# Splitting and spreading row maxima in an attention kernel: upper half words in place of casts, and one ScalarE copy in place of two VectorE copies

**Profiler page.** One profiled execution on the slowest core, in us unless ns is written; L12 is line 12 of the kernel. 1 busy time (PEld: TensorE's weight loads), 2 busy tenths in 40 slices (PEclk: granted clock), 3 DMA queues, 4 the chain that ended last, 5 costly groups with the idle time before them and its releaser, 6 DMA issues. The chain is left out here.

```text
span 1336.8 us, 32834 instructions
## 1 busy us (share of the span) xinstructions
PE 1095.4 (82%) x9894; PEld 774.9 (58%) x9895; DVE 1033.5 (77%) x2469; ACT 567.6 (42%) x1025; POOL 489.0 (37%) x603
## 2 busy tenths in 40 slices
PE   3778888989888788888888753599999999999970
PEld 2445656666655555565655432467777777777750
DVE  1669999998987898899898775377778777777754
ACT  1334555555544555666565530122223232232224
POOL 1224344334423434545443466022323223223224
PEclk7779999999999899999998875799999999999995
DMA  8477866786648488689778657662222222222227
GB/s 194 115 164 172 183 143 180 170 205 125 177 85 202 98 223 219 165 252 249 172 212 235 180 189 256 252 225 46 43 43 44 43 43 41 43 44 42 43 32 256
DMA packets 153668, 194.00 MB, mean 145 GB/s; under 512 B 30636, under 2 KB 133948, under 8 KB 149323
## 3 DMA queue, kind: packets, MB, share of 16 engines
q1 hardware_dynamic: 139144, 174.67, 50.1%
q0 software_dynamic: 13296, 17.83, 7.8%
q10 hardware_dynamic: 1152, 0.53, 0.2%
HBM read 122.63 MB, written 66.16 MB: 141 GB/s over the span
## 5 line engine op out<-in xcount | busy, mean ns | idle before, releaser
L1401 PE MATMUL HB<-xhi,W 128*128 128x128 f16 x2272 | 292.0, 221 | 21.5 <-issue 14.8
L1401 PEld LDWEIGHTS HB<-xhi,W 128*128 x2272 | 201.5, 98 | 66.9 <-issue 48.3
L1606 POOL DMA_INDIRECT d_sums<-ysc,tok x71 | 111.0, 1563 | 320.2 <-ACT ysc L1467 193.3
L1401 PE MATMUL HB<-xlo,W 128*128 128x128 f16 x1136 | 224.4, 220 | 0.0
L837 DVE TENSOR_REDUCE mneg<-SA 128x4 f32<-128x1024 f32 x128 | 156.5, 1223 | 46.5 <-PE SA L689 44.4
L1117 ACT ACTIVATE PT<-SB 128x1024 f32<-128x1024 f32 x128 | 131.1, 1024 | 141.4 <-PE SB L737 139.5
L1523 DVE SCALAR_TENSOR_TENSOR hlo<-HB,hhi 128x512 f16<-128x512 f32 x142 | 98.2, 691 | 55.4 <-ACT hhi L1459 51.6
L1401 PEld LDWEIGHTS HB<-xlo,W 128*128 x1136 | 111.7, 98 | 49.6
L1459 ACT ACTIVATE hhi<-HB 128x512 f16<-128x512 f32 x142 | 84.2, 593 | 116.6 <-DVE HB L1515 116.5
L1467 ACT ACTIVATE ysc<-yb,wv 128x256 f32<-128x256 f32 x71 | 36.1, 508 | 192.6 <-DVE yb L1547 187.4
L1515 DVE SCALAR_TENSOR_TENSOR HB<-HB,SC,b1c 128x512 f32<-128x512 f32 x142 | 107.0, 753 | 13.3 <-PE HB L1401 7.4
(11 more groups left out here) (207 smaller groups left out, 2438.8 us busy)
## 6 DMA issues: line engine op xcount, KB each, us to landing
wst<-in_w SPq DMA_DIRECT2D x32, 1024.0 KB, 10.1
d_w<-w SPq DMA_DIRECT2D x16, 1024.0 KB, 7.9
W<-d_w SPq DMA_DIRECT2D x16, 1024.0 KB, 7.2
k_stack<-d_k SPq DMA_DIRECT2D x96, 128.0 KB
XB<-d_rows SPq DMA_DIRECT2D x65, 130.0 KB
d_q<-q_part SPq DMA_DIRECT2D x16, 384.0 KB, 5.8
d_k<-k_part SPq DMA_DIRECT2D x16, 384.0 KB, 2.7
q_stack<-d_q SPq DMA_DIRECT2D x16, 384.0 KB, 4.6
```

The costliest lines, as they stand in the source:

```text
L1401: mm = pe.matmul(out, w.rearrange("p e n -> p (e n)"), x[n % 2][:, k, :], start=(k == 0 and half == 0 and x is xhi), stop=(k == KT - 1 and ...
L1606: pool.indirect_dma_start(YS, bass.IndirectOffsetOnAxis(ap=tok[n % 6][:, 0:1], axis=0), ysc[n % 2][:, :], None, compute_op=ALU.add).then_i ...
```

**Old kernel.**

| what | value |
|---|---|
| time, median of 3 runs (lowest to highest) | 1343.54 us (1339.74 to 1343.96) |
| profiled execution: its time, its span | 1338.73 us, 1336.8 us |
| mean granted TensorE clock | 0.932 |
| busy over the span: PE, DVE, ACT, POOL | 1095.4, 1033.5, 567.6, 489.0 us |

**Computes.**

```
scores = einsum('bqhd,bkhd->bhqk', q, k) / sqrt(16) + bias     # 16 heads of 16 columns
attn   = softmax(scores)
out    = einsum('bhqk,bkhd->bhqd', attn, v) @ Wo + bo
x      = layernorm(x + out)
# the same with keys and values of the context and a mask, then
x      = layernorm(x + sum over 2 chosen experts of relu(x w1 + b1) w2 + b2)
```

**Patch.** The negated maxima go into the first of three float32 slots of a new tile `peaks`, which has two copies used in turn by even and odd units; `tops` is a view of the upper 16 bits of each float32, read as bf16. The first part is the upper half of the maximum; the second is the upper half of the maximum less the first part; the third is the upper half of what is left. TensorE turns the view. The turned parts are read from PSUM by ScalarE, at the head of a unit, and written to four heads in one instruction. The other lines of the diff are in the kernel's code above.

```diff
+    peaks = sb("peaks", [P, 2, QT, AUX])
+    tops = peaks[...].bitcast(BF16).rearrange("p s t (c w) -> p s t c w", w=2)[:, :, :, :, 1]
 maxima (TensorE)
-            last(pe, u, i, 2, "mcopy")
+            last(pe, u, i, 2, "aux")
-                mm = pe.transpose(MT[0:AUX, t * P:(t + 1) * P], MTp[:, t, 0:AUX], identb[:, :])
+                mm = pe.transpose(MT[0:AUX, t * P:(t + 1) * P], tops[:, (u - 1) % 2, t, :], identb[:, :])
 top (VectorE)
+            if half == 0:
+                last(dve, u, i, 2, "MT")
-                dve.tensor_reduce(mneg[:, :, 2 * half:2 * half + 2]...
+                dve.tensor_reduce(peaks[:, u % 2, :, 3 + 2 * half:5 + 2 * half]...
 spread_and_divide (VectorE), now divide
-                dve.tensor_copy(mts[0:AUX, :], MT[0:AUX, 0:L]).then_inc(sem(f"mcopy{c}"), 1)
-                dve.tensor_copy(stack[q][PROD:PROD + AUX, GH * g:GH * g + GH, :],
-                                mts[0:AUX, :].unsqueeze(1).to_broadcast([AUX, GH, L])
-                                ).then_inc(sem(f"aux{c}"), 1)
 split_maxima (VectorE)
-                chain.put(dve.tensor_copy(p0, mneg[:, :, :]))
-                chain.put(dve.tensor_tensor(mr[:, :, :], mneg[:, :, :], p0, ALU.subtract))
+                chain.put(dve.tensor_tensor(whole[1], whole[0], top[0], ALU.subtract))
             gap(u, 0, i)
-                chain(dve.tensor_copy(p1, mr[:, :, :]))
-                dve.tensor_tensor(p2, mr[:, :, :], p1, ALU.subtract).then_inc(sem(f"mparts{c}"), 1)
+                dve.tensor_tensor(whole[2], whole[1], top[1], ALU.subtract).then_inc(sem(f"mparts{c}"), 1)
 ScalarE
+        def spread(u, i):
+            mine, b, g = group(u, i, 1)
+            if not on(b):
+                return
+            c, q = ("", "q") if mine else ("c", "cq")
+            wait(act, f"MT{c}", NG * b + g + 1)
+            act.activation(stack[q][PROD:PROD + AUX, GH * g:GH * g + GH, :],
+                           MT[0:AUX, 0:L].unsqueeze(1).to_broadcast([AUX, GH, L]), ACT.Copy
+                           ).then_inc(sem(f"aux{c}"), 1)
         def step(i, mode):
             for u in range(2 * NG):
+                spread(u, i)
                 gap(u, 0, i)
```

More of the change, by code:

```diff
@@ L296, in attention @@
     PT = sb("PT", [P, 2, GH, 2, L])
[L297 to L300, removed]
+    peaks = sb("peaks", [P, 2, QT, AUX])
+    tops = peaks[:, :, :, :].bitcast(BF16).rearrange("p s t (c w) -> p s t c w", w=2)[:, :, :, :, 1]
     avs = sb("avs", [P, L])
@@ L813, in _ @@
             dve.tensor_scalar(cols[:, n, :], cols[:, n, :], SQ, None, ALU.mult).then_inc(sem("cols"), 1)
-        dve.memset(MTp[:, :, :], 1.0)
+        dve.memset(peaks[:, :, :, :], 1.0)
         dve.wait_ge(sem("ld_const"), 16)
@@ L834, in top @@
                 return
+            if half == 0:
+                last(dve, u, i, 2, "MT")
             if mine:
                 wait(dve, "S", 2 * (NG * b + g) + half + 1)
-                dve.tensor_reduce(mneg[:, :, 2 * half:2 * half + 2].rearrange("p t j -> p j t"),
+                dve.tensor_reduce(peaks[:, u % 2, :, 3 + 2 * half:5 + 2 * half].rearrange("p t j -> p j t"),
                                   SA[:, :, :].rearrange("p j (t n) -> p j t n", n=L),
@@ L841, in top, with divide @@
                 wait(dve, "Sc", NG * b + g + 1)
-                dve.tensor_reduce(mneg[:, :, :].rearrange("p t j -> p j t"),
+                dve.tensor_reduce(peaks[:, u % 2, :, 3:3 + GH].rearrange("p t j -> p j t"),
                                   SA[:, :, 0:4 * LC].rearrange("p a (c n) -> p a c n", n=LC),
                                   AX.X, ALU.max, negate=True).then_inc(sem("maxc"), 1)
-        def spread_and_divide(u, i):
-            mine, b, g = group(u, i, 1)
+        def divide(u, i):
             mine3, b3, g3 = group(u, i, 3)
-            c, q = ("", "q") if mine else ("c", "cq")
             c3 = "" if mine3 else "c"
-            if on(b):
-                wait(dve, f"MT{c}", NG * b + g + 1)
-                dve.tensor_copy(mts[0:AUX, :], MT[0:AUX, 0:L]).then_inc(sem(f"mcopy{c}"), 1)
             turned = AV[:, 0:QT * P].rearrange("p (t j c) -> p t j c", t=QT, c=2 * HD)
@@ L859, in spread_and_divide @@
                 chain.put(dve.reciprocal(rc[:, :, :], turned[:, :, :, HD]))
-            if on(b):
-                wait(dve, f"mcopy{c}", NG * b + g + 1)
-                dve.tensor_copy(stack[q][PROD:PROD + AUX, GH * g:GH * g + GH, :],
-                                mts[0:AUX, :].unsqueeze(1).to_broadcast([AUX, GH, L])
-                                ).then_inc(sem(f"aux{c}"), 1)
             if on(b3):
@@ L879, in split_maxima @@
             c = "" if mine else "c"
-            p0, p1, p2 = (MTp[:, :, 3 + GH * a:3 + GH * (a + 1)] for a in range(PARTS))
+            whole = [peaks[:, u % 2, :, 3 + GH * a:3 + GH * (a + 1)] for a in range(PARTS)]
+            top = [tops[:, u % 2, :, 3 + GH * a:3 + GH * (a + 1)] for a in range(PARTS)]
             if on(b):
                 wait(dve, f"max{c}", (2 if mine else 1) * (NG * b + g + 1))
-                chain.put(dve.tensor_copy(p0, mneg[:, :, :]))
-            if on(b):
-                chain.wait()
-                chain.put(dve.tensor_tensor(mr[:, :, :], mneg[:, :, :], p0, ALU.subtract))
+                chain.put(dve.tensor_tensor(whole[1], whole[0], top[0], ALU.subtract))
             gap(u, 0, i)
@@ L1029, in step @@
                     top(u, 0, i)
-                    spread_and_divide(u, i)
+                    divide(u, i)
                 else:
-                    spread_and_divide(u, i)
+                    divide(u, i)
                     top(u, 0, i)
@@ L1044, in step @@
                     routes(u, i)
-        iterations(step, dve, chain, 8 * 3 + 8)
+        iterations(step, dve, chain, 8 * 2)
         block_table(dve, chain, sem, rt, cmp[:, :, :])
```

**Predicted.** In the attention stage VectorE was taken as busiest, TensorE close behind with little idle time to give; somewhat over half of 43 us of waits, scaled to 27 us, gave 1343.5 - 27 = 1317 us, range 1284 to 1350.

**Effect.** Slower: a run takes 2.0% more time than it did.

The changed kernel takes 1369.74 us (median; 1365.32 to 1371.02) against 1342.17 us of the kernel before, run beside it: a ratio of 1.0201, 95% interval 1.0186 to 1.0216. It is slower by 27.6 us, where 27 us less was forecast. The profiled execution took 1375.91 us, 6 us above the median, at a mean granted clock of 0.905 where the other executions had 0.910 to 0.915, so its trace shows somewhat more of the lower clock than the median execution had.

What follows compares the result with a forecast made beforehand.

Steps and rivals of the forecast that it cites:

- VectorE loses 1.26 us per group, ScalarE gains 1.02: Attention stage, 109 groups in 620 us: VectorE sheds 137 us of work, ScalarE takes on about 111 us.
- somewhat over half of TensorE's waits for the copied maxima: Attention stage: of TensorE's 43 us per 620 waiting for copied maxima, somewhat over half returns, about 27 us stage-wide.
- the copy at ScalarE mostly hides: Attention stage: two or three other items in TensorE's queue before the maxima's user mostly cover ScalarE's copy; no separate size.
- the copy comes late where ScalarE still has its exponential and projections to do: Attention stage: exception to the hiding, where ScalarE still has work of the step before; no size given.
- The way to the other side that was named: From step 9 on, 60 groups' score matmuls wait some 0.6 us longer: +36 us, 1379 at worst; slower given 0.18.
- The 176.4 and 170.7 us: Attention stage: busy times of VectorE and TensorE per 200 us, which the prediction assigned to the table's third stretch.
- half of 36 us on top of 1343.5: Slower case from step 9 on with half the 36 us delay, which the prediction put at 1355 us.

**Why the prediction was wrong.**

The change moved the copying of the turned maxima from two VectorE instructions to one ScalarE instruction, and shortened the split from four VectorE instructions to two. The forecast was 1317 us; measured were 1369.74 us.

A step of this kernel has eight units, one for each group of four heads. In each unit TensorE turns the maxima of a group, and the second score matmuls of that group wait for their copy to the query stack. "The sixth unit" is the first in which these matmuls are those of cross-attention. Times "in 14 steps" are cut from the traces at the turnings.

- **VectorE loses 1.26 us per group, ScalarE gains 1.02: right.** Over 128 groups VectorE lost 163 us (1.27 each) and ScalarE gained 133 (1.04); the new copy took 1012 ns.
- **Not VectorE's busy time comes back, but somewhat over half of TensorE's waits for the copied maxima: right in kind, for seven units of eight.** Between 100 and 720 us these waits, outside the sixth unit, fell from about 37 to about 17 us. The seven units became 25.5 us shorter in 14 steps; with the split alone, and the copies left on VectorE, they were already 16.6 us shorter. VectorE's freed time turned into waiting: its row maxima waited 74.5 us for TensorE's scores between 100 and 720 us, 14.3 before.
- **"TensorE's queue puts two or three other items between the turned maxima and their user, so the copy at ScalarE mostly hides": this step failed.** In the sixth unit of every step there are two items, but short ones and no projection: one further turning and eight score matmuls, done 1.1 us after the turning of the maxima started. The copy was done only 3.2 us after it: at the moment when the maxima were turned, ScalarE still had 1.9 us of an exponential, the context keys' eviction and the copy of their first part ahead of it. TensorE idled 2.2 to 2.8 us, once per step in all 14, where it had idled 0.4 us before, and that unit lost 53.9 us in 14 steps. The prediction did say that the copy comes late where ScalarE still has its exponential and projections to do, but gave that no price of its own in the sum.
- **The clock wasn't in the sum.** Behind that idle time the granted clock fell from 1.00 to about 0.5, that is from 2.4 to 1.2 GHz, in 12 of the 14 steps, and the matmuls that followed took nearly twice as long; the value projection averaged 532 ns for 392. With 16 useless matmuls put into that idle time the kernel took 1346.56 us, 23 less, and the sixth unit lost 25.8 us in place of 53.9. The Trainium skill's page "TensorE: Matmul & The Clock Gate" (Part 1) has it that "the default state is throttled, and activity releases the throttle"; the trace agrees, since added activity alone kept the clock up.
- **The way to the other side that was named, every group delayed by some 0.6 us from step 9 on because ScalarE also halves weights there, was the right engine with the wrong place.** In the sixth unit the eight steps that halve no weights lost 3.6 us each, and the six that do lost 4.2: the halving added about 0.6 us, but in one unit of eight and on top of a loss that was there without it.
- **Two slips of the prediction change nothing in its sum.** The 176.4 and 170.7 us are those of the stretch from 300 to 500 us (the third stretch has 180.8 and 173.7), and half of 36 us on top of 1343.5 is 1361.5 and not 1355 us.

The main cause is the place of the new copy in ScalarE's queue in one unit of each step: that unit lost 53.9 us in 14 steps, where the other seven together gained 25.5. With the copy moved ahead of the eviction and the part copy in that unit alone, the same work took 1329.76 us, 40 us less and faster than before the change (ratio 0.9904, 0.9876 to 0.9931), and the unit's 14 steps 81.0 us in place of 125.2. With the split kept and the copies left on VectorE it took 1317.55 us (0.9805, 0.9768 to 0.9841); that this is the time forecast for the whole change is chance. So the split is worth 24 us, ScalarE's copy costs 52 us on top of it, and 40 of those go by the order. Of the other 12, the traces show 6.6 in 14 steps: the reordered sixth unit, where the copy still stands behind an exponential, is 11.5 us longer than with VectorE's copies (81.0 against 69.5), and the other seven are 4.8 us shorter. Where the rest lies was not followed.

The Trainium skill's page "Perfetto Trace Analysis" (Optimizing Scalar/DVE Operations) says that with VectorE saturated, offloading some of its work to ScalarE "may make sense". Here VectorE was busy for 181 of 200 us before the change, and the offload as placed lost 52 us against leaving the copies on VectorE, and 12 us in the better order: what decided was less the load than what stood ahead in the queue.

**What to carry to other kernels.**

When work moves to another engine with a fixed order of its own, take each place where it lands, not the average: what stands ahead of it in the new queue, and how much its user's queue holds to cover that. A wait that recurs once per step is found by cutting the trace at an instruction that occurs once per unit and comparing unit by unit; totals hide it under gains elsewhere. A new idle time of TensorE has to be priced with the slower matmuls that may follow it, which here were half of the loss in the unit.

**What the runs showed of the hardware.**

With the change as made, TensorE idled 2.2 to 2.8 us in the sixth unit of each of 14 steps. In one step the granted clock was at 0.50 to 0.53 for the 6 us of work behind an idle time of 2.26 us; in another step it stayed at 1.00 behind the same 2.26 us, and in a third behind 2.8 us. In all the clock fell in 12 of the 14 steps, and the unit took from 6.8 to 10.4 us; what decides between the steps these runs don't show. In the reordered kernel the unit took 5.8 us in all 14 steps: idle times of 1.24 us there, and of 0.42 us in the kernel before, left the same matmuls at the lengths that they have at a granted clock of 1.00. The upper half of a float32, read as bf16 at a stride of two, was turned by TensorE in 0.28 us for the pair, the same as the packed tile before.
